# Two chunks of the last row group squared on GpSimd instead of ScalarE

**Profile.** One profiled execution on the slowest core, in us unless ns is written; L12 is line 12 of the kernel. 1 busy time (PEld: TensorE's weight loads), 2 busy tenths in 40 slices (PEclk: granted clock), 3 DMA queues, 4 the chain that ended last, 5 costly groups with the idle time before them and its releaser, 6 DMA issues.

```text
span 1018.5 us, 9362 instructions
## 1 busy us (share of the span) xinstructions
PE 1003.3 (99%) x3439; PEld 465.4 (46%) x3439; DVE 930.3 (91%) x467; ACT 926.8 (91%) x451; POOL 807.7 (79%) x1076
## 2 busy tenths in 40 slices
PE   8999999999999999999999999999999999999996
PEld 5543444444444444444444444444444444444785
DVE  0899999999999989999998999999899998989994
ACT  6789999989898998989999898998989899899994
POOL 6497989888998978888887897888798798879401
PEclk9999999999999999999999999999999999999998
DMA  9988998889799888979888897988889898898701
GB/s 314 348 291 270 312 310 276 303 279 315 255 319 306 284 280 288 316 243 315 292 285 281 281 313 252 318 290 277 296 268 310 277 296 282 284 315 264 255 6 33
DMA packets 167728, 282.59 MB, mean 277 GB/s; under 512 B 83072, under 2 KB 100096, under 8 KB 167680
## 3 DMA queue, kind: packets, MB, share of 16 engines
q0 software_dynamic: 147456, 269.03, 79.2%
q1 hardware_dynamic: 19648, 12.73, 4.1%
q10 hardware_dynamic: 576, 0.20, 0.1%
HBM read 277.17 MB, written 4.19 MB: 276 GB/s over the span
## 4 chain that ended last, share of the span: by engine, by line
PE 89%; ACT 4%; DVE 3%; issue 3%; DMA 1%; SPq 0%; POOL 0%; POOLq 0%; DVEq 0%
PE acc L594 77%; PE work L579 6%; ACT t_tiles L448 2%; ACT junk L436 1%; DVE a_tiles L340 1%; PE work L566 1%; PE acc L544 1%; ACT a_tiles L427 1%; DVE t_tiles L349 1%; DMA g_sb<-in_x 1%; PE acc L618 1%; PE work L618 1%; PE acc L633 1%; PE work L557 1%; PE acc L604 0%
## 5 line engine op out<-in xcount | busy, mean ns | idle before, releaser
L724 POOL DMA_DIRECT2D a_tiles<-in_adj x1024 | 748.3, 739 | 156.6 <-PE work L579 91.8
L594 PE MATMUL acc<-t_tiles,g_sb 128*128 128x512 f32 x1920 | 842.1, 596 | 2.8 <-ACT t_tiles L448 2.8
L349 DVE STREAM_TRANSPOSE t_tiles<-a_tiles 128x4096 f32<-128x4096 f32 x128 | 568.1, 4438 | 31.1 <-ACT a_tiles L427 30.2
L594 PEld LDWEIGHTS acc<-t_tiles,g_sb 128*128 128x128 f32 x1920 | 360.3, 190 | 460.9 <-issue 455.6
L448 ACT ACTIVATE t_tiles<-t_tiles 128x4096 f32<-128x4096 f32 x128 | 461.8, 3608 | 60.5 <-DVE t_tiles L349 60.5
L427 ACT ACTIVATE a_tiles<-a_tiles 128x4096 f32<-128x4096 f32 x105 | 378.6, 3605 | 0.0
L342 DVE TENSOR_SCALAR a_tiles<-a_tiles 128x4096 f32<-128x4096 f32 x105 | 237.2, 2259 | 1.5 <-DMA a_tiles<-in_adj 1.5
L340 DVE SCALAR_TENSOR_TENSOR a_tiles<-a_tiles 128x4096 f32<-128x4096 f32 x23 | 100.9, 4385 | 27.8 <-DMA a_tiles<-in_adj 27.8
L579 PE MATMUL work<-a_tiles,fold_bf 128*32 128x512 bf16 x960 | 65.4, 391 | 1.3 <-issue 1.3
L702 POOL TENSOR_TENSOR o_sb<-y_sb,mean 128x512 f32<-128x512 f32 x15 | 27.1, 1804 | 37.3 <-DVE var_eps L334 37.0
L579 PEld LDWEIGHTS work<-a_tiles,fold_bf 128*32 128x32 bf16 x960 | 19.8, 94 | 53.0 <-issue 37.8
(11 more groups left out here) (65 smaller groups left out, 180.8 us busy)
## 6 DMA issues: line engine op xcount, KB each, us to landing
a_tiles<-in_adj POOLq DMA_DIRECT2D x1024, 256.0 KB, 4.8
x_sb<-in_x SPq DMA_DIRECT2D x16, 256.0 KB, 2.8
out_dram<-o_sb SPq DMA_DIRECT2D x15, 256.0 KB, 3.4
g_sb<-in_x SPq DMA_DIRECT2D x3, 1024.0 KB, 10.5
g_sb<-in_x SPq DMA_DIRECT2D x4, 256.0 KB, 4.3
out_dram<-o_sb SPq DMA_DIRECT2D x2, 128.0 KB, 2.7
eye_sb<-in_eye ACTq DMA_DIRECT2D x1, 64.0 KB, 3.3
junk<-in_L_gnn_W_proj ACTq DMA_DIRECT2D x1, 64.0 KB, 3.7
```

The source lines that it names most:

```text
L349: V.transpose(t_tiles[:, k % T_RING, :].rearrange("p (b i r) -> p i b r", i=STRIPS, r=32), a_chunk(k).rearrange("p i (b r) -> p i b r", r= ...
L594: ins = T.matmul(acc[:, g % 2, :], g_sb[:, c, b, :], t_tiles[:, k % T_RING, b * GROUP:(b + 1) * GROUP], start=(c == 0 and b == 0), stop=(c ...
L724: pool.dma_start(a_tiles[32 * q + j:32 * q + 32:4, n % A_RING, :, :], strips[j::4, :, at:at + RUN]).then_inc(a_loaded[n % A_RING], 16)
```

**Old kernel.**

| | us |
|---|---|
| median of 3 runs | 1018.93 (1018.66 to 1020.72) |
| profiled execution, its own time | 1020.3 |
| span of its trace | 1018.5 |
| PE busy | 1003.3 (99%) |
| DVE busy | 930.3 (91%) |
| ACT busy | 926.8 (91%) |
| GpSimd (POOL) busy, mostly DMA issue | 807.7 (79%) |
| one DVE square (L340), mean | 4.385 |
| one DVE cut (L342), mean | 2.259 |
| one ACT Square (L427), mean | 3.605 |
| one DVE transpose (L349), mean | 4.438 |
| one ACT Tanh (L448), mean | 3.608 |

**Computes.**

```python
sim = jnp.tanh(adj * adj)
filt = sim * (adj > 0).astype(sim.dtype)
vals, idx = jax.lax.top_k(filt, 350)          # per row
new_adj = zeros_like(filt).at[rows, idx].set(where(arange(350) < nnz, vals, 0.0))
h2 = jnp.tanh(x @ W_proj + b_proj)
feat = jax.nn.relu(new_adj @ (h2 @ W_gcn) + b_gcn)
out = layernorm(x + feat)
```

**Modification.** Chunks 3 and 7 of the last group are no longer cut on DVE and squared on ACT. GpSimd takes both steps: a `tensor_scalar` with max(., 0) and a `tensor_tensor` multiply, each on the 128 x 4096 tile in place. Chunk 3 is squared between the issue of the last-but-one wide load (chunks 4 and 5) and that of the last one (chunks 6 and 7), chunk 7 after the issue of the last. Two semaphores are added, and those who wait for these two chunks wait on the new one.

```diff
+ON_POOL = (3, 7)
...
-        on_vector = [k % ON_VECTOR == 0 or k < HEAD or LAST <= k < ALL - 1 and k % 4 != 3 for k in range(ALL)]
+        on_pool = [LAST + c for c in ON_POOL]
+        on_vector = [k % ON_VECTOR == 0 or k < HEAD or LAST <= k < ALL - 1 and k not in on_pool for k in range(ALL)]
...
         def wait_squared(engine, k):
-            engine.wait_ge(squared_v if on_vector[k] else squared_s, squares_of_kind(k))
+            if k in on_pool:
+                engine.wait_ge(squared_g, on_pool.index(k) + 1)
+            else:
+                engine.wait_ge(squared_v if on_vector[k] else squared_s, squares_of_kind(k))
...
             for k in range(ALL):                      # DVE
                 g, c = divmod(k, CHUNKS)
-                square(k)
+                if k not in on_pool:
+                    square(k)
...
-                if not on_vector[k]:                  # ACT
+                if not on_vector[k] and k not in on_pool:
                     square(k)
...
+            def square(k):                            # GpSimd
+                a = a_chunk(k)
+                pool.wait_ge(a_loaded[k // 2 % A_RING], 256 * (k // 2 // A_RING + 1))
+                G.tensor_scalar(a, a, 0.0, None, ALU.max).then_inc(cut_g, 1)
+                pool.wait_ge(cut_g, on_pool.index(k) + 1)
+                G.tensor_tensor(a, a, a, ALU.mult).then_inc(squared_g, 1)
             for n in range(ALL_WIDE):
                 load_wide(n)
                 g, w = divmod(n, WIDES)
                 if w == 1 and g >= 2:
                     normalise(g - 2)
+                if n == ALL_WIDE - 2:
+                    square(on_pool[0])
+            square(on_pool[1])
             normalise(GROUPS - 2)
```

More of the change, by code:

```diff
@@ L130, in build @@
         squared_s = sem("squared_s")
+        cut_g = sem("cut_g")
+        squared_g = sem("squared_g")
         turned = sem("turned")
@@ L178, in a_chunk @@
             return a_tiles[:, k // 2 % A_RING, :, low:low + QUARTER]
-        on_vector = [k % ON_VECTOR == 0 or k < HEAD or LAST <= k < ALL - 1 and k % 4 != 3 for k in range(ALL)]
+        on_pool = [LAST + c for c in ON_POOL]
+        on_vector = [k % ON_VECTOR == 0 or k < HEAD or LAST <= k < ALL - 1 and k not in on_pool for k in range(ALL)]
         def squares_of_kind(k):
-            return on_vector[:k + 1].count(on_vector[k])
+            return len([j for j in range(k + 1) if on_vector[j] == on_vector[k] and j not in on_pool])
         def wait_squared(engine, k):
-            engine.wait_ge(squared_v if on_vector[k] else squared_s, squares_of_kind(k))
+            if k in on_pool:
+                engine.wait_ge(squared_g, on_pool.index(k) + 1)
+            else:
+                engine.wait_ge(squared_v if on_vector[k] else squared_s, squares_of_kind(k))
         EXACT_STEPS = 2 + 6 * STEP_BITS + 11
```

**Forecast.** TensorE was taken to bound the kernel, just behind ACT in the last group; chunk 3 1.8 us later, about 1 us more at chunk 6's square, against some 0.5 us won by ACT, sum to +2.3 us: 1021.2 us, range 1017.4 to 1025.5.

**Effect.** The edit cost 1.5% of the run time.

The kernel with the change took 1034.43 us (median of 5 runs, 1034.27 to 1035.54) against 1018.93 us before: 15.5 us slower, ratio 1.0151 with a 95% interval of 1.0137 to 1.0165. Its profiled execution took 1034.43 us with a span of 1032.6 us. GpSimd's cut is L739, its multiply L741.

What follows compares the result with a forecast made beforehand.

Steps and rivals of the forecast that it cites:

- who waits: Last group, chunk 3: GpSimd would wait for DVE's running square of chunk 2, so its start moved from 943.38 to 946.2.
- priced 1 us: Later in the last group, chunk 7's cut on GpSimd holds back DVE's square of chunk 6, about 1 us more.
- The cut was taken as 5 us: GpSimd's one-input cut of a chunk, without a row, taken as 5 us, between DVE's 2.26 and 8.3.
- the multiply, taken as 8.3 us: GpSimd's multiply of a chunk, scaled from 1.04 us for 512 elements to about 8.3 us.
- the prediction's own sum: Chunk 3 on GpSimd: start at 946.2, cut 5 us, multiply 8.3 us, ready near 959.5, 1.8 us later than before.
- lateness: Rival in the experiments: the lost time comes from GpSimd delivering its chunk late, by about 20 us of work a chunk.
- ACT's fixed order of counting and Tanh: Last group: ACT counts chunk k, then applies Tanh to chunk k-1; chunk 3's 1.8 us delay shifts these and TensorE.
- the last load would land before DVE wanted it: Load of chunks 6 and 7: starts 8 us later, but still lands before DVE wants it.
- TensorE loses about 1.6 us in this group: Last group: TensorE runs just behind ACT and loses about 1.6 us, all that the change can win.

**Why the prediction was wrong.**

The change moves the squares of chunks 3 and 7 in the last group of rows to GpSimd, each as a cut at zero and a multiply. It was predicted to cost 2.3 us (1021.2 us, range 1017.4 to 1025.5); it cost 15.5 us (1034.43 us, ratio 1.0151, interval 1.0137 to 1.0165). The direction was right, the size was not.

**The main cause.** GpSimd's one-input cut takes 10.55 us, and DVE squares, which read two inputs, stood until near its end. In the kernel with the change DVE's square of chunk 2 took 14.71 us and that of chunk 6 10.61 us instead of 4.38. DVE, ACT and TensorE stand in a row behind them. With the cuts put back on DVE, and only the multiplies left on GpSimd, the kernel took 1021.43 us against 1019.80 before on the same chip (1.0018, interval 1.0008 to 1.0027): nearly all of the loss was gone. That edit takes away the long holds and 10.55 us of GpSimd's work a chunk together; how the two share the loss is said under the sizes and the rival below.

**How the delay adds up in the trace.** These lines are of the kernel before (DVE's timeline with the square of chunk 6 and the transpose of chunk 5, ACT's with the Tanh of chunk 5, then the chain where TensorE begins chunk 5; start us, duration us, what):

```profile
974.33 4.38 DVE L340 SCALAR_TENSOR_TENSOR a_tiles<-a_tiles 128x4096 f32<-128x4096 f32 x1
978.63 4.43 DVE L349 STREAM_TRANSPOSE t_tiles<-a_tiles 128x4096 f32<-128x4096 f32 x1
...
984.57 3.60 ACT L448 ACTIVATE t_tiles<-t_tiles 128x4096 f32<-128x4096 f32 x1
...
988.22 0.70 PE acc L618 x2
```

With the change, DVE came to the square of chunk 6 8.06 us late: 10.33 us of hold at chunk 2, less the 2.25 us cut that it no longer made. With 6.23 us of hold at chunk 6, the transpose of chunk 5 began 14.3 us late (992.93 against 978.63). Before, that chunk's Tanh had started 1.5 us after its transpose ended, so 12.8 us reached TensorE, which began chunk 5 at 1001.06 instead of 988.22. Then TensorE, having waited 6.3 us, was granted only 0.50 of its clock (1.2 GHz) from 1001.06 to 1006.00, and chunk 7 began 15.2 us late (1017.57 against 1002.41), 2.3 us more. The spans of the two profiled executions differ by 14.1 us (1032.6 against 1018.5), as the stretch after DVE's last instruction was 1.1 us shorter with the change (3.0 against 4.1); the medians differ by 15.5.

**The step that failed first: who waits.** The prediction took one row, in which a small GpSimd subtraction under a DVE square took 1.74 us instead of 1.04, as a sign that GpSimd would wait for the running square and then start. It priced 2.8 us of waiting on GpSimd and none on DVE for chunk 2. That row fits two engines that exclude each other; it did not show that it is always GpSimd that waits. In the change DVE's square waited: in all five cases where a cut met a square that had to wait, the square ended 2.55 to 2.57 us after the cut's recorded end, however early its record had begun. In every case but that of chunk 2 the one whose record began first made the other wait, and a 10.55 us instruction does so far longer than a 4.38 us one. For chunk 6 the prediction did see DVE as the one that waits, but priced 1 us; it was 6.23.

The Trainium skill, page "SBUF — State Buffer", section "Who interferes with whom", says that a DVE instruction with two inputs in SBUF (the on-chip memory that holds these tiles) contends with a GpSimd instruction that reads SBUF, that what they contend for is an exclusive lock, and that the order of issue decides which of them is blocked. The traces mostly agree: with only the multiply on GpSimd, a DVE square begun 4.1 us into the multiply took 7.16 us and ended 4.28 us after it; and a power over a 128 x 4 tile, begun 0.2 us after a DVE square, took 5.05 us where it takes 1.03 alone. For chunk 2 the records don't: there, in the change and again with chunk 3 alone on GpSimd, the square's record begins some 1.6 us before the cut's, and the square was the one that waited. The other cases do not tell why: a square 0.2 us old made the small power wait, one 3.45 us old made a cut wait 0.8 us, and in the kernel before the subtraction, directly behind a load's issue as this cut was, waited for a square 3.55 us old. What decided the case of chunk 2 was not settled.

**The sizes.** The cut was taken as 5 us, between DVE's 2.26 and the multiply's 8.3; alone, beside transposes only, it took 10.55 us, above both. The assumption that one input is cheaper than two was wrong here: the multiply, taken as 8.3 us, took 7.01 us alone. The Trainium skill, page "GPSIMD Engine Reference", section "Engine selection", calls one-input work on GpSimd roughly line-rate; this instruction, at 10.55 us for 4096 elements a partition where DVE takes 2.26, does not agree, and the measurement decides. With 10.55 and 7.01 in the prediction's own sum, chunk 3 would have been ready at 963.8 instead of 959.5, 4.3 us more than forecast, which gives about 1025.5 us. Nor would the right side of the wait have been enough. With both GpSimd squares made to begin only after the DVE square before them, as the prediction had it for chunk 3, the kernel still took 1030.97 us against 1020.08 before on the same chip, 10.9 us more. So by time the wrong side of the wait is worth only 4 to 5 of the 15.5 us (an estimate, 15.5 less 10.9); the rest goes with GpSimd's length and lateness, of which the sum with the right sizes holds a part.

**The strongest rival, lateness.** GpSimd needs 17.6 us for a square (10.55 + 7.01) and delivers late. In the kernel with the change that cost nothing on top: no engine waited for its results, because DVE's held squares were later still. It is not harmless, though. With both GpSimd squares begun only after the DVE square before them, so that the long holds were gone, the ratio to the kernel before was 1.0108 (1.0091 to 1.0125). That is less than the change's 1.0151, so the holds set the end in the change; yet most of the loss was left, now as waiting for GpSimd (12.2 us by ACT for chunk 3) and for the last load behind it. The two costs overlap and do not add. With chunk 7 alone on GpSimd, the early start that holds DVE (1024.62 us) and the late start that does not (1023.30 us) could not be told apart by time.

**What held.** The path through ACT's fixed order of counting and Tanh to TensorE was right. That the last load would land before DVE wanted it came true by luck: its issue began 12.1 us later than before (963.28 against 951.17), not 8, it was there at 979.92, and DVE came for it at 982.39 only because DVE was itself 8.06 us late. With the long holds gone, DVE waited 3.5 us for it. That TensorE loses about 1.6 us in this group, and that no more was to be won, no run tested.

**What to carry to other kernels.**

Before work moves from DVE or ACT to GpSimd, look at what DVE runs at that time: a long GpSimd instruction that reads SBUF can hold a two-input instruction of DVE nearly to its own end, as the cut did here, and the loss lands on DVE's chain, in lines that were not edited. A row in which a short instruction waited hints that two engines exclude each other; price the wait on both sides, by the longer of the two. And measure an instruction of the very kind on the engine: one input was not cheaper than two here.

**What the runs showed of the hardware.**

- GpSimd's `tensor_scalar` with one operation over 128 x 4096 float32 took 10.52 to 10.57 us wherever it did not wait, its `tensor_tensor` of a tile with itself 7.01 us where it did not wait.
- DVE's transposes, one input, kept their 4.4 us beside either of them.
- A DVE square held by the cut ended 2.55 to 2.57 us after it in five cases, so, if it then took its usual 4.38 us, it began 1.8 us before the cut's recorded end (an estimate). In the one case in which the multiply held it, it ended 4.28 us after.
- Waits of TensorE of 5.4 and 6.3 us were followed by 3.8 and 4.9 us at a granted clock of 0.50, the lower level (1.2 GHz).
